# First layer of a four-layer transformer kernel: every engine's order of stages written anew

**Trace summary.** One profiled execution on the slowest core, in us unless ns is written; L12 is line 12 of the kernel. 1 busy time (PEld: TensorE's weight loads), 2 busy tenths in 40 slices (PEclk: granted clock), 3 DMA queues, 4 the chain that ended last, 5 costly groups with the idle time before them and its releaser, 6 DMA issues. The chain is left out here.

```text
span 1536.9 us, 31339 instructions
## 1 busy us (share of the span) xinstructions
PE 1308.2 (85%) x10866; PEld 1042.4 (68%) x10866; DVE 943.9 (61%) x1843; ACT 846.2 (55%) x2494; POOL 491.9 (32%) x490
## 2 busy tenths in 40 slices
PE   5777777777777775589999999999999999997797
PEld 3555566665666554478888887878878788885464
DVE  4566656565656544376667666676666666664354
ACT  4566565556565634365655555555555665653443
POOL 3343333333434321023333333333333333333000
PEclk8889898989888987889999999999999999998899
DMA  4030000000000000010000000000000000000110
GB/s 156 8 142 8 11 7 10 7 10 7 10 7 3 11 1 1 28 42 2 8 1 9 2 1 10 1 9 1 1 10 1 10 1 1 2 1 1 50 41 27
DMA packets 18578, 25.50 MB, mean 17 GB/s; under 512 B 1360, under 2 KB 16912, under 8 KB 18064
## 3 DMA queue, kind: packets, MB, share of 16 engines
q1 hardware_dynamic: 18448, 23.77, 4.7%
HBM read 21.67 MB, written 2.10 MB: 15 GB/s over the span
## 5 line engine op out<-in xcount | busy, mean ns | idle before, releaser
L1017 POOL TENSOR_TENSOR prob<-prob,l_z_inv 128x512 f32<-128x512 f32 x256 | 261.0, 1041 | 469.1 <-DVE l_z_inv L1258 469.1
L1177 ACT ACTIVATE prob<-psum,l_neg_max 128x256 f32<-128x256 f32 x512 | 236.0, 473 | 245.7 <-DVE l_neg_max L1252 245.7
L674 ACT ACTIVATE ring_e<-ring_e,neg_max 128x128 f32<-128x128 f32 x512 | 163.8, 394 | 142.9 <-DVE neg_max L795 142.9
L1252 DVE TENSOR_REDUCE l_neg_max<-psum 128x2 f32<-128x512 f32 x256 | 164.1, 683 | 14.9 <-PE psum L1071 14.9
L568 PE MATMUL psum<-ident,ring_e 128*128 128x128 f32 x512 | 89.7, 304 | 79.7 <-ACT ring_t L681 75.7
L1083 PEld LDWEIGHTS psum<-ident,prob 128*128 128x128 f32 x1024 | 110.8, 142 | 51.6 <-issue 48.0
L1099 PE MATMUL psum<-pT,vs 128*64 128x256 f32 x1024 | 139.9, 394 | 5.5 <-DVE aTl L1268 5.4
L1083 PE MATMUL psum<-ident,prob 128*128 128x128 f32 x1024 | 141.8, 281 | 1.3 <-issue 1.2
L568 PEld LDWEIGHTS psum<-ident,ring_e 128*128 128x128 f32 x512 | 68.3, 157 | 103.1 <-ACT ring_e L674 91.3
L450 POOL TENSOR_TENSOR ring_e<-ring_e,cross_add 128x512 f32<-128x512 f32 x64 | 81.5, 1287 | 169.7 <-DVE ring_e L790 169.7
L1263 DVE COPY pT<-psum 128x512 f32<-128x512 f32 x128 | 88.2, 689 | 57.1 <-PE psum L1083 57.0
(11 more groups left out here) (197 smaller groups left out, 3292.6 us busy)
## 6 DMA issues: line engine op xcount, KB each, us to landing
wz_raw<-wz_in SPq DMA_DIRECT2D x2, 1536.0 KB, 9.1
x_in<-x SPq DMA_DIRECT2D x8, 256.0 KB, 2.7
cT<-ctxT SPq DMA_DIRECT2D x8, 256.0 KB, 2.7
w<-w_in SPq DMA_DIRECT2D x2, 1024.0 KB, 11.5
l_ub<-ctx_in SPq DMA_DIRECT2D x8, 256.0 KB, 3.7
cg<-ctx_in SPq DMA_DIRECT2D x4, 512.0 KB, 3.8
out<-fin SPq DMA_DIRECT2D x4, 512.0 KB, 2.8
wi_raw<-wi_in SPq DMA_DIRECT2D x1, 1536.0 KB, 14.4
```

The lines of the kernel that those rows point to most:

```text
L674: last = nc.scalar.activation(e, e, ACT.Exp, bias=neg_max[:, n % RE, h:h + 1])
L1017: pool.tensor_tensor(e, e, z_inv[:, t % RE, h, :].unsqueeze(2).broadcast_to([P, 2, D]), ALU.mult)\
L1177: last = nc.scalar.activation(prob[:, t % RE, h, qt * D:(qt + 1) * D], score_bank[h][:, qt * D:(qt + 1) * D], ACT.Exp, bias=neg_max[:, t % ...
L1252: nc.vector.tensor_reduce(neg_max[:, t % RE, h, :], score_bank[h].rearrange("p (t c) -> p t c", t=2), AX.X, ALU.max, negate=True).then_inc ...
```

**Old kernel.**

- median of 3 runs: 1527.47 us (1522.78 to 1533.39)
- the profiled execution: 1539.91 us, span 1536.9 us, mean granted clock 0.927
- busy in the span: PE 1308.2 us (85%), PEld 1042.4 (68%), DVE 943.9 (61%), ACT 846.2 (55%), POOL 491.9 (32%)
- last scores of the first layer: 589 us; its last exponentials start at 601.5 us
- TensorE busy, 40 slices of 38.4 us: `5777777777777775589999999999999999997797`
- granted clock, tenths: `8889898989888987889999999999999999998899`

**Reference program.**

```python
ln_out = layernorm(hidden_states, ln1_s, ln1_b)
q, k, v = jnp.split(ln_out @ w_qkv + b_qkv, 3, axis=-1)
ctx = merge_heads(attention(split_heads(q), split_heads(k), split_heads(v), ltor_mask))   # 16 heads of 16
x = hidden_states + ctx @ w_ao + b_ao
q = layernorm(x, ln2_s, ln2_b) @ w_q + b_q
k, v = jnp.split(encoder_states @ w_kv + b_kv, 2, axis=-1)
ctx = merge_heads(attention(split_heads(q), split_heads(k), split_heads(v), cross_mask))
x = x + ctx @ w_co + b_co
return x + gelu(layernorm(x, ln3_s, ln3_b) @ w1 + b1) @ w2 + b2                            # 256 -> 1024 -> 256

# attention, per head of 128 x 128 scores:
scores = scores * mask - 10000.0 * (1.0 - mask)
probs = jax.nn.softmax(scores, axis=-1)
```

**Modification.** Each engine gets a written list of its stages in place of one loop over steps with common delays. `units(stage, s)` runs an attention stage for the unit s of the body, `pairs(stage, off, ...)` a stage of the pair `off` bodies back. Self-attention now runs one body later, cross-attention three bodies after the pair's start instead of two, the MLP four to five instead of three; there are 13 bodies instead of 11, and 5 instead of 3 are written out ahead of the loop. The row sums have a function and an event of their own and come ahead of the product with the values; the reciprocal stands apart from the division, the MLP's polynomial apart from its argument. The operations, their sizes and the rings (RH = 2, as before) are the same. Parts in which waits are only rewritten for the new offsets are left out.

```diff
-    L_M, L_E, L_T, L_P, LEAD_S, L_V, L_N = 1, 1, 2, 2, 1, 6, 7
+    RH = 2
-        BESIDE = {0: [("T2", -3), ("cv", -2)], 1: [("f0", -3)], 2: [("f1", -3), ("T0", 0)], 3: [("q", 0)],
-                  4: [("k", 0)], 5: [("f2", -3)], 6: [("o", -1)], 7: [("f3", -3)], 8: [("v", 0)], 9: [("ck", -1)],
-                  10: [("T1", -1)], 11: [("y0", -3)], 12: [("co", -2)], 13: [("cq", -1)], 15: [("y1", -3)]}
-        BODIES = R0 + 3
-        LIKE = 5
+        BODIES = R0 + 5
+        LIKE = 6
+        FILLED = [("cv", -3), ("y0", -5), ("q", -1), ("k", -1), ("T2", -4), ("f0", -4), ("y1", -5), ("f1", -4),
+                  ("o", -2), ("ck", -2), ("f2", -4), ("T1", -2), ("f3", -4), ("cq", -2), ("v", -1), ("co", -3),
+                  ("T0", 0)]
...
+            def units(stage, s):
+                if unit(j, g, s):
+                    stage(*unit(j, g, s))
+            def pairs(stage, off, *more):
+                if pair(j, g, off) is not None:
+                    stage(pair(j, g, off), g + off, *more)
...
 TensorE
-                for s in range(STEPS):
-                    if (s + LEAD_S) % QUAD == 0 and unit(j, g, s + LEAD_S):
-                        scores(*unit(j, g, s + LEAD_S))
-                    for name, i in beside(j, g, s):
...
-                    if unit(j, g, s - L_T):
-                        turn(*unit(j, g, s - L_T)[3:])
-                    if (s - L_V) % QUAD == 0 and unit(j, g, s - L_V):
...
-                        times_v(*unit(j, g, s - L_V))
+                units(turn, -3)
+                pairs(linear, -3, "cv")
+                units(turn, -2)
+                pairs(linear, -5, "y0")
+                pairs(linear, -1, "q")
+                units(turn, -1)
+                units(scores, 4)
+                pairs(linear, -1, "k")
+                pairs(linear, -4, "T2")
+                units(turn, 0)
+                units(sums, -4)
+                units(times_v, -4)
+                units(turn, 1)
+                pairs(linear, -4, "f0")
+                units(turn, 2)
+                pairs(linear, -5, "y1")
+                units(turn, 3)
+                units(scores, 8)
...
+                units(turn, 11)
+                units(scores, 16)
+                pairs(linear, -3, "co")
+                pairs(linear, 0, "T0")
+                units(turn, 12)
+                units(sums, 8)
+                units(times_v, 8)
 ScalarE
-                    if unit(j, g, s - L_E):
-                        exponentials(*unit(j, g, s - L_E)[3:])
-                    if unit(j, g, s - L_P):
-                        copy_turned(*unit(j, g, s - L_P)[3:])
+                units(exponentials, -3)
+                units(copy_turned, -4)
+                pairs(read, -1, "T0")
+                units(exponentials, -2)
+                units(copy_turned, -3)
...
+                units(exponentials, 4)
+                units(copy_turned, 3)
+                pairs(tanh, -4, 0)
+                units(exponentials, 5)
+                units(copy_turned, 4)
+                pairs(hidden, -4, 1)
...
 VectorE
-                    if unit(j, g, s - L_M):
-                        maxima(*unit(j, g, s - L_M)[3:])
-                    for k in {0: (0, 1), 1: (1, 2)}.get(s % QUAD, ()):
-                        if unit(j, g, s + k):
-                            multiply(*unit(j, g, s + k))
-                    if (s - L_N) % QUAD == 0 and unit(j, g, s - L_N):
-                        divide(*unit(j, g, s - L_N))
...
+                units(multiply, 4)
+                units(maxima, 3)
+                units(multiply, 5)
+                units(multiply, 6)
+                units(invert, -4)
+                units(maxima, 4)
+                units(multiply, 7)
+                pairs(polynomial, -4, 0)
+                units(divide, -4)
+                pairs(argument, -4, 0)
+                units(maxima, 5)
...
+                pairs(polynomial, -4, 3)
+                pairs(normalise, 0, 0, x_in)
+                pairs(spread_values, -1, "v", 0, "bv0")
+                pairs(argument, -4, 3)
+                units(maxima, 14)
+                pairs(gated, -4, 2)
+                pairs(cross_addend, -2)
```

More of the change, by code:

```diff
@@ L297, in bodies @@
         def bodies(eng, body):
-            for g in range(3):
+            for g in range(5):
                 body(g, g)
-            with eng.Fori(3, R0) as j:
+            with eng.Fori(5, R0) as j:
                 body(j, LIKE)
@@ L315, in unit, with stages, of_pair, wait_of @@
             a = int(s < U)
-            i = pair(j, g, -2 if a else 0)
+            i = pair(j, g, -3 if a else -1)
             if i is None:
                 return None
-            at = (1, U * g + s - U) if g <= 1 else (R0, U + s) if g == R0 + 1 else (j, s)
+            at = (2, U * (g - 1) + s - U) if g <= 2 else (R0 + 1, U + s) if g == R0 + 2 else (j, s)
             return a, i, s % U, at[0], at[1]
[L322 to L342, removed]
+        def stages(j, g):
+            def units(stage, s):
[4 more added lines that the diff above has]
+                    stage(pair(j, g, off), g + off, *more)
+            return units, pairs
+        def of_pair(event, i, p, a, u, per=1):
+            if p < 0:
+                return None
+            b, s = p + (3 if a else 1), u + (0 if a else U)
+            if isinstance(i, int):
+                at = (2, U * (b - 1) + s - U) if b <= 2 else (R0 + 1, U + s) if b == R0 + 2 else (b, s)
+            else:
+                at = (i + (3 if a else 1), s)
+            return event.at(at[0], at[1] // per)
+        def wait_of(eng, w):
+            if w is not None:
+                eng.wait_ge(*w)
         block = ctx.enter_context(nc.Block())
@@ L389, in _ @@
                 sp.dma_start(w[:, :, :], v[src].rearrange("(c p) n -> p c n", p=P)).then_inc(s, 16)
-            next_x(1)
-            next_x(2)
-            next_ctx(1)
             for w, src, c in ((wz0_raw, "wz_in", 0), (wz1_raw, "wz_in", 1), (wi0_raw, "wi_in", 0)):
                 sp.dma_start(w[:, :], v[src][c * P:(c + 1) * P, :]).then_inc(l1_weights_in, 16)
[L396 to L402, removed]
+            for g in range(1, R0 + 2):
+                if g >= 3:
+                    next_ctx(g - 2)
+                    next_mask(g - 2)
+                if g < R0:
+                    next_x(g)
             sp.wait_ge(w_mask, 16)
@@ L446, in add_mask @@
                 add = (cross_add[:, u // QUAD, :] if a else self_add[:, :]).unsqueeze(1).broadcast_to([P, QUAD, P])
-                if u == 0 and a == 1:
-                    pool.wait_ge(*cross_add_made.at(i))
+                if u == 0:
+                    if a == 1:
+                        pool.wait_ge(*cross_add_made.at(i))
+                    else:
+                        pool.wait_ge(dve_consts, DVE_CONSTS)
                 pool.wait_ge(*scores_mul.at(ri, n))
@@ L452, in body @@
             def body(j, g):
-                i0, i1, i2, i3 = (pair(j, g, -k) for k in range(4))
-                for s in range(STEPS):
[L455 to L472, removed]
+                units, pairs = stages(j, g)
+                units(add_mask, 2)
+                units(add_mask, 3)
+                units(add_mask, 4)
+                units(add_mask, 5)
+                pairs(add_bias, -3, 1, x_co, x_1, "bco", "co")
+                units(add_mask, 6)
+                units(add_mask, 7)
+                units(add_mask, 8)
+                units(add_mask, 9)
+                pairs(add_bias, -1, 0, x_ao, x_in, "bao", "o")
+                pairs(inverse_std, -2, 1)
+                units(add_mask, 10)
+                units(add_mask, 11)
+                pairs(add_bias, -4, 2, x_mlp, x_2, "b2", "y1")
+                units(add_mask, 12)
+                units(add_mask, 13)
+                pairs(inverse_std, 0, 0)
+                units(add_mask, 14)
+                units(add_mask, 15)
+                units(add_mask, 16)
+                pairs(inverse_std, -3, 2)
+                units(add_mask, 17)
             bodies(pool, body)
@@ L512, in tokens_out, with linear @@
                 filled(name, last, g)
-            def work(name, i, g):
+            def linear(i, g, name):
                 both = list(range(NB))
+                if g == 0:
+                    for w, user in ((w_qkv, "q"), (w_ao, "o"), (w_q, "cq"), (w_kv, "ck"), (w_kv, "cv"), (w_co, "co"),
+                                    (w_1, "f0"), (w_2, "y0")):
+                        if user == name:
+                            pe.wait_ge(w, 16)
+                if name in ("o", "co"):
+                    pe.wait_ge(*of_pair(heads_out, i, g, int(name == "co"), U - 1, QUAD))
                 if name[0] == "T":
@@ L570, in turn, with sums @@
                 last.then_inc(turned.sem, 1)
+            def sums(a, i, u, ri, n):
+                pe.wait_ge(ones_made, 2)
+                pe.wait_ge(*probsT_done.at(ri, n + QUAD - 1))
+                pe.wait_ge(*heads_out.at(ri, n // QUAD - 1))
```

(150 more changed lines are left out.)

138 lines of the change are left out of this document (48 added, 90 removed).

**Forecast.** The prediction took in-order hand-overs between engines to bound the first layer's body. Savings of 8 us (idle) and 2 us (clock) a body give 70 us over 7 bodies: 1527 - 70 + 5 = 1462 us, range 1420 to 1505.

**After the run.** Run time went down by 10.1%.

The kernel after takes 1376.67 us (median of 4 runs, 1375.40 to 1376.91) against 1530.43 us for the kernel before on the same chip: the ratio is 0.8993 (95% interval 0.8944 to 0.9042), 154 us less.

A forecast was written before the change was run, and what follows sets the result against it.

The forecast's parts named there:

- What bounds the body: First layer's body of 69.2 us: in-order hand-overs bound it; TensorE's waits for normalised rows and ScalarE's copies are 12.6 us.
- Half of TensorE's 16 idle us saved, 8 us a body: First layer's body: half of the some 16 us that TensorE idles is saved, 8 us a body.
- 2 us a body more from the clock: First layer's body: TensorE's granted clock falls less often, which saves 2 us more a body.
- Over 7 full bodies: First layer: a body falls to about 59 us, which over 7 full bodies saves 70 us.
- 5 us for a longer tail: End of the first layer: the last pairs' MLP stages stand later, which costs 5 us.

The follow-up runs named there:

- the two variants with four: Kernel before with all VectorE's readings of TensorE products loosened, four bodies ahead of the loop: 1469.56 us; the same with the score product a step earlier: 1481.24 us.
- variant with four bodies: Kernel before with all VectorE's readings of TensorE products loosened, the second output half included, and four bodies ahead of the loop instead of three: 1469.56 us.

**Why the prediction was right in direction and too small.**

The prediction saw the first layer's body, the work on one pair of batches, as bound by hand-overs between engines that run their instructions in order. It forecast 1462 us; measured are 1376.67 us against 1530.43.

The main cause of the gain, shown: VectorE is no longer held up at side stages whose producer stands in the same step. Its waits at the MLP's polynomial and gate and at the two output halves fell from 114.4 to 18.2 us over seven bodies (from the first cross addend, which comes once a body, to the last), and these became 131 us shorter together. With these stages and two of the four tanh put back beside their producers in the new order, the kernel took 1570.0 us, 193 us more than the kernel after and more than the kernel before. Moved the other way, in the old order, reading the MLP's products one step later and its gate two steps later gave 1474.9 us, 55 us less than before, and loosening every reading on VectorE ended the first layer at 554.8 us instead of 646.3: 91.5 of the 150.7 us by which the kernel after ends it earlier. The "Engine vs sequencer instructions" section of the Trainium skill's page "PSUM — Partial Sum Buffer" says that VectorE's queue is strictly first in, first out. The trace with the stages put back fits: in 200 us VectorE waited 58.0 us for ScalarE at the MLP, ScalarE 51.1 us for VectorE's maxima and TensorE, at the score product, 38.8 us for VectorE's multiplications. This last wait is not in the list of the kernel before, whose score product stands a step later, so the 193 us probably hold more than the price of the readings.

Point by point:

- What bounds the body: right in kind, but read off an engine that waited at second hand. The prediction named TensorE's waits, 12.6 us a body for normalised rows and for ScalarE's copies. With VectorE's MLP stages, the tanh and the first output half alone loosened, and nothing moved on TensorE, these two fell from 47.5 us in 260 us to 17.5 us in 200. VectorE was idle for 25.9 us of a mean body of 69.2, 16.3 of them at the MLP and the outputs, and its idle time fell by 17.3 us while the body fell by 18.7.
- Half of TensorE's 16 idle us saved, 8 us a body: this step failed by size. The half had no row behind it. Idle time went from 15.9 to 4.2 us a body, 11.6 us less.
- 2 us a body more from the clock: this term was mis-sized the most. TensorE's busy time fell from 53.4 to 46.3 us a body, 7.1 us, as the mean granted clock went from 0.86 to 0.98; an estimate that takes busy time as the inverse of the mean clock gives 6.5 of them to the clock (53.4 x (1 - 0.86 / 0.98)). The windows of the kernel before, at a mean of 0.87, held some 0.13 x 53 = 7 us for a clock that comes back to full, by the same sort of estimate.
- "Over 7 full bodies": the seven intervals are 131 us shorter. They are not all full ones: four full bodies took 75.1 us each and now take 54.7. From the first to the last exponentials the kernel before took 577.6 us (23.9 to 601.5) and the kernel after 423.2 (29.7 to 452.9), 154.4 us less, so the ends outside the seven gained another 23 us.
- 5 us for a longer tail: wrong. From the last exponentials to the last output it is 42.7 us, against 44.8. The start of the pipeline costs 5.8 us instead (first exponentials at 29.7 us against 23.9).
- Nothing was forecast outside the first layer. From its last output to the end the kernel took 890.6 us and now takes 878.1, 12.5 us less, with the same code there.

In the two profiled spans the parts add up: +5.8 - 154.4 - 2.1 - 12.5 = -163.2 us, from 1536.9 to 1373.7. The forecast had -65. Of the 98.2 us between them 35.7 are the clock's term, 25.5 the idle time's, 23.2 the ends', and 13.8 the tail, the start and the part behind the first layer. The profiled execution of the kernel before took 1539.91 us, 9.5 us above its median, so up to that much of the 163.2 us is its own.

What is only partly settled: the 59 us of the first layer that loosened readings in the old order did not give. One piece of the new order is known, the score product ahead of the turn and the values' product: with it alone put back behind them the kernel took 1430.3 us, 54 us more. In the old order the same product a step earlier cost 33 us alone and 19 and 12 us on top of loosened readings. So its worth depends on something else that the change brought. The order of TensorE's linear stages, the larger offsets between pairs, the new lists on GpSimd and ScalarE, and SyncE's loads, written out where they were a loop, are candidates; none was tried apart.

**What to carry to other kernels.**

In a pipeline of in-order engines, sum the idle time of each engine by what ended it, and follow each wait to its source. Here GpSimd and ScalarE stood longest, for VectorE, and VectorE stood 1 to 4 us at a time at side stages, the MLP and the outputs, that the next unit does not need. Move such a reader a few steps behind its producer. Removing a wait does not give its whole length: with one of 37 us over seven bodies gone, the layer ended 9 us earlier, and another wait had grown by 15.

Price TensorE's clock with the gaps, but not by their sum alone. In four full bodies TensorE was idle for 22% at a mean clock of 0.86 in the kernel before, and for 26% at 0.89 in the same kernel with its score product a step earlier; what set the clock apart there is open.

A place that is right in one order of stages can be wrong in another (the same move of the score product: 54 us gained, 12 to 33 us lost), so test it in the order that it is meant for. And time the untouched part of a kernel by itself before giving a difference of 1% to the edit.

**What was not expected of the hardware.**

The second layer's code is the same in all these kernels, and it took 576 to 577 us (first to last result) in the kernel after and in its variants, 588 us in the kernel before and its variants with three bodies of the first layer written out ahead of that layer's loop, and 608 us in the two variants with four. The kernel after has five. Most of the difference stands at the score product of the second layer's loop, in waits for which the profile names nothing but "issue": 9.3 of 11.5 us, and 23.7 of 31.5. TensorE's waits in the second layer, the kernel before, 831 to 1419 us:

```profile
PE psum L1071 <- issue: 9.3, 5, 2.0
```

The variant with four bodies ahead of the loop, 739 to 1347 us:

```profile
PE psum L1075 <- issue: 23.7, 5, 4.9
```

In the kernel after no such row stands among TensorE's waits of that layer. Five is also the number of returns in its loop of six rounds; (588 - 577) / 5 = 2.2 us and (608 - 577) / 5 = 6.2 us for each. The pages of the profile count the instruction transfers of the first queue that carries them: for the kernel before, the kernel after and the variant with four bodies

```profile
q8 instruction: 82, 1.34, 0.4%
```

```profile
q8 instruction: 46, 0.75, 0.2%
```

```profile
q8 instruction: 87, 1.43, 0.4%
```

Where these packets fall is closer to the point. In 360 us of the second layer's loop the kernel before (870 to 1230 us) and the variant with four bodies (780 to 1140 us) have

```profile
q8 instruction: 35, 0.57, 0.7%
```

```profile
q8 instruction: 32, 0.52, 0.6%
```

and in the kernel after, from 700 to 1150 us, this queue has no packet at all. So the loop fetches instructions in the kernels where it is slower; but the two slower ones fetch about as much, and wait 2.2 and 6.2 us at a return. The Trainium skill, page "Runtime: NRT & Kernel Launch", section "Instruction fetch mechanics", says that instructions come in blocks of 16 KiB, ahead of need as long as the code runs straight, and that a taken branch to a block no longer held has to wait for it. The packets agree with the size of the block (1.34 MB / 82 = 16.3 KB), and the place and number of the waits fit a branch that has to wait. That the length of the first layer's code shifts the second layer's loop against these blocks, and so decides whether and how long it waits, is an inference, not shown: no run changed the code's length alone.
